# A two-layer gated linear-attention kernel on one core: float32 outs from turned gates and more banks at the tail, an earlier bias product, table load, offset and mask rows at the head

## The edit

At the head the bias product of the q and v weight rows comes first on TensorE and its row is loaded sooner; the table load of ScalarE comes before the third load of x; `x_offset` of item 0 and the weights of k stand sooner on VectorE; the first two mask rows are loaded broadcast from the input and turned into addends by GpSimd; the four embedding loads and the indicators move from ScalarE's queue to SyncE's. In every item `y_neg` is gone: `y_z` subtracts the mean from `y_mv`, and `bn_aggr` waits for the `y_z` that read it. In layer 2 `x_offset` stands sooner in a step. At the tail the gates of items 28 to 31 are turned by TensorE, copied by ScalarE in float32, and multiplied by float32 weights; the outs of items 25 to 31 take five banks in turn; items 30 and 31 have their film scale and shift straight from `y_n` on VectorE, and items 28 and 29 have their shift on GpSimd. The step lists of the tail are reordered.

```diff
-    SCALE_ON_DVE, SHIFT_ON_DVE = LAST - 2, LAST - 4
-    ASIDE = (LAST - 3, LAST - 1)
+    SCALE_ON_DVE, SHIFT_ON_DVE = LAST - 2, LAST - 2
+    LAST_OUTS = LAST - 7
     X_VAR_ON_DVE = 4
     EARLY = 4
-    LATE = LAST - 2
+    LATE = LAST - 4
...
+        gt = [w_raw[0][:, i * N:(i + 1) * N] for i in range(2)]
...
-            return ps_k[:, :] if a.index in ASIDE else ps_eo[:, :]
+            late = (ps_eo[:, :], ps_k[:, :], ps_eq[:, :], ps_y[:, 0:BANK], ps_y[:, BANK:2 * BANK])
+            return late[(a.index - LAST_OUTS) % len(late)] if a.index >= LAST_OUTS else ps_eo[:, :]
...
             def mask_row(a):
 
                 j, p = a.index, a.parity
-                if j == 0:
+                if a.first_two:
+                    sp.dma_start(m_row[p][:, :], mask0_row[a.sequence].partition_broadcast(P)).then_inc(m_row_in[p], 16)
+                    return
+                if j == 2:
                     sp.wait_ge(mask_rows_out, 16 * L)
-                if not a.first_two:
-                    sp.wait_ge(k_neg_ready, j - 1)
+                sp.wait_ge(k_neg_ready, j - 1)
                 sp.dma_start(m_row[p][:, :], mask_dram[a.layer, a.sequence].partition_broadcast(P)).then_inc(m_row_in[p], 16)
...
                 load_column_terms()
                 load_k_weights()
+                load_bias_row()
                 load_masks()
                 load_qv_weights()
-                store_mask_rows()
-                load_bias_rows()
                 mask_row(at(0))
                 mask_row(at(1))
+                load_embedding(0, 0)
+                load_embedding(0, 1)
+                load_embedding(0, 2)
+                load_embedding(0, 3)
+                load_indicators()
+                store_mask_rows()
+                load_out_bias()
                 mask_row(at(2))
                 mask_row(at(3))
...
-            def turned_g_high(a):
-
-                j, p = a.index, a.parity
+            def turned_g(a):
+
+                j = a.index
                 act.wait_ge(g_turned, j - LATE + 1)
-                act.wait_ge(o_done, j - 1)
-                nc.scalar.activation(gt_hi[p][:, :], turned_g_bank(a), ACT.Copy, scale=G_SCALE).then_inc(gt_hi_made, 1)
+                if j - 2 >= LATE:
+                    act.wait_ge(o_done, j - 1)
+                nc.scalar.activation(gt[a.parity], turned_g_bank(a), ACT.Copy, scale=G_SCALE * W_SCALE).then_inc(gt_made, 1)
...
                 load_group(1)
+                exp_table()
                 load_group(2)
                 load_cond()
-                load_embedding(0, 0)
-                load_embedding(0, 1)
-                load_embedding(0, 2)
-                exp_table()
-                load_embedding(0, 3)
-                load_indicators()
                 x_normalise(at(0))
                 load_group(3)
                 load_group(4)
+                turned_z_high(at(0))
+                k_weights_high(0)
+                cond_half_tanh()
+                x_normalise(at(1))
                 load_rows(1)
-                turned_z_high(at(0))
-                cond_half_tanh()
-                k_weights_high(0)
-                x_normalise(at(1))
...
+            def first_mask_rows(a):
+
+                p = a.parity
+                pool.wait_ge(m_row_in[p], 16)
+                pool.tensor_scalar(m_row[p][:, :], m_row[p][:, :], -1.0, MASK0 * QKV_SCALE, ALU.add, ALU.mult)\
+                    .then_inc(m_row_made, 1)
...
-                    last = pool.tensor_scalar(part(y_z[p], t), part(y_n[p], t), y_neg[p][:, t:t + 1],
-                                              y_rstd[p][:, t:t + 1], ALU.add, ALU.mult)
+                    last = pool.tensor_scalar(part(y_z[p], t), part(y_n[p], t), y_mv[p][:, 3 * t:3 * t + 1],
+                                              y_rstd[p][:, t:t + 1], ALU.subtract, ALU.mult)
...
                 x_power(at(0))
                 x_power(at(1))
+                first_mask_rows(at(0))
                 x_power(at(2))
+                first_mask_rows(at(1))
+                x_power(at(3))
                 add_out_bias(at(0))
                 indicators_in_place()
-                x_power(at(3))
                 add_out_bias(at(1))
                 x_variance(at(4))
                 x_power(at(4))
...
-            def turned_g_low(a):
-
-                j, p = a.index, a.parity
-                dve.wait_ge(gt_hi_made, j - LATE + 1)
-                vec.scalar_tensor_tensor(gt_lo[p][:, :], turned_g_bank(a), G_SCALE, gt_hi[p][:, :], ALU.mult, ALU.subtract)\
-                   .then_inc(gt_lo_made, 1)
-
             def k_shift(a):
 
                 j, p = a.index, a.parity
                 dve.wait_ge(k_done, j + 1)
-                dve.wait_ge(m_row_in[p], 8 * (j - p) + 16)
+                if a.first_two:
+                    dve.wait_ge(m_row_made, j + 1)
+                else:
+                    dve.wait_ge(m_row_in[p], 8 * (j - p) + 16)
...
                 dve.wait_ge(y_bn, j + 1)
+                if not a.first_two:
+
+                    dve.wait_ge(y_z_ready, j - 1)
...
-                    dve.wait_ge(y_z_ready, j - 1)
-                vec.tensor_scalar(y_neg[p][:, :], y_mv[p][:, 0:3 * T:3], -1.0, None, ALU.mult)
+                    dve.wait_ge(y_rstd_ready, j - 1)
...
                 if a.index >= SCALE_ON_DVE:
                     j, p = a.index, a.parity
-                    dve.wait_ge(y_z_ready, j + 1)
+                    dve.wait_ge(y_stats_ready, j + 1)
                     dve.wait_ge(film_ab_in[p], 8 * (j - p) + 16)
                     dve.wait_ge(*shifted(j - 2))
-                    film_scale_of(a, vec).then_inc(h_half_late, 1)
+                    for t in range(T):
+                        last = vec.scalar_tensor_tensor(part(h_half[p], t), part(y_n[p], t), y_mv[p][:, 3 * t:3 * t + 1],
+                                                        film_ab[p][:, 0:D], ALU.subtract, ALU.mult)
+                    last.then_inc(h_half_late, 1)
 
             def film_shift(a):
 
                 if a.index >= SHIFT_ON_DVE:
                     j, p = a.index, a.parity
                     dve.wait_ge(*scaled(j))
+                    dve.wait_ge(y_rstd_ready, j + 1)
                     dve.wait_ge(g_ready, j - 1)
-                    film_shift_of(a, vec).then_inc(h_late, 1)
+                    for t in range(T):
+                        last = vec.scalar_tensor_tensor(part(h[p], t), part(h_half[p], t), y_rstd[p][:, t:t + 1],
+                                                        film_ab[p][:, D:2 * D], ALU.mult, ALU.add)
+                    last.then_inc(h_late, 1)
...
                 x_statistics(at(0))
                 x_aggregate(at(0))
                 x_variance(at(0))
+                x_offset(at(0))
                 x_statistics(at(1))
-                x_offset(at(0))
                 mask_rows()
                 x_aggregate(at(1))
                 x_variance(at(1))
+                k_weights(0)
                 x_offset(at(1))
                 x_statistics(at(2))
-                k_weights(0)
                 x_aggregate(at(2))
                 turned_z_low(at(0))
...
+                if s > B + 4:
+                    do(x_offset, item(s, 1))
...
-                film_shift(at(28))
+                gate(at(27))
                 y_variance(at(29))
-                gate(at(27))
+                att_scale(at(30))
                 q_maximum(at(31))
-                att_scale(at(30))
+                g_low(at(27))
                 q_shift(at(31))
-                g_low(at(27))
+                y_sums(at(30))
+                att_scale(at(31))
+                y_divide(at(30))
+                gate(at(28))
+                y_statistics(at(30))
                 residual(at(25))
-                att_scale(at(31))
-                gate(at(28))
-                y_sums(at(30))
-                film_shift(at(29))
-                y_divide(at(30))
-                g_low(at(28))
-                y_statistics(at(30))
+                y_aggregate(at(30))
+                gate(at(29))
+                y_sums(at(31))
+                y_variance(at(30))
+                film_scale(at(30))
+                y_divide(at(31))
+                film_shift(at(30))
+                y_statistics(at(31))
+                y_aggregate(at(31))
+                gate(at(30))
+                y_variance(at(31))
+                film_scale(at(31))
+                film_shift(at(31))
                 residual(at(26))
-                y_sums(at(31))
-                y_aggregate(at(30))
-                y_divide(at(31))
-                y_variance(at(30))
-                y_statistics(at(31))
-                gate(at(29))
-                y_aggregate(at(31))
+                gate(at(31))
                 residual(at(27))
-                y_variance(at(31))
-                g_low(at(29))
-                film_scale(at(30))
-                film_shift(at(30))
-                film_scale(at(31))
-                gate(at(30))
```

(150 more changed lines are left out.)

## The program it belongs to

```python
xn = layernorm(x) * ln_w + ln_b
q = softmax((xn @ Wq + bq).reshape(b, t, h, dh), axis=-1)
k = softmax((xn @ Wk + bk + mask).reshape(b, t, h, dh), axis=1)   # over tokens
v = ((xn @ Wv + bv) * keep).reshape(b, t, h, dh)
att = einsum('bnhd,bnhl->bhdl', k, v)
y = einsum('bnhd,bhdl->bnhl', q, att).reshape(b, t, d)
scale, shift = split(silu(emb) @ W_emb + b_emb, 2)
hh = (layernorm(y) * ln2_w + ln2_b) * (1 + scale) + shift
x = x + silu(hh) @ W_out + b_out
```

## Baseline

| what | value |
|---|---|
| median of 3 runs | 284.26 us (283.45 to 284.73) |
| profiled execution, its own time | 284.62 us |
| span of the profiled execution | 282.6 us |
| TensorE busy | 263.6 us (93%) |
| VectorE busy | 264.9 us (94%) |
| ScalarE busy | 217.9 us (77%) |
| GpSimd busy | 217.1 us (77%) |
| TensorE busy in 0 to 6, 6 to 12, 12 to 18 us | 1.07, 4.99, 5.87 us |
| TensorE busy in 260 to 266, 266 to 272, 272 to 278, 278 to 283 us | 5.25, 2.00, 5.61, 1.24 us |
| granted TensorE clock in 272 to 278 us | 0.72 |

### Profiler output for the unedited kernel

How to read it: one execution, slowest core, us unless ns; L and a number is a source line. 1 busy time by engine, 2 the same in 40 slices (tenths; PEclk the granted TensorE clock), 3 DMA queues, 4 the chain that set the end, 5 groups by cost and what they waited for, 6 DMA issues and landing times.

```text
span 282.6 us, 8947 instructions
## 1 busy us (share of the span) xinstructions
PE 263.6 (93%) x2772; PEld 189.7 (67%) x2772; DVE 264.9 (94%) x872; ACT 217.9 (77%) x497; POOL 217.1 (77%) x294
## 2 busy tenths in 40 slices
PE   3889999999999999999999999999999999999665
PEld 2346767666777577777777767777777777776543
DVE  3679999999999998999999999999999999999983
ACT  1557987886787789887799989999999999797320
POOL 1056589999999999999999888888988886694230
PEclk9999999999999999999999999999999999999979
DMA  6995358974956887566559764595575699977863
GB/s 221 372 336 145 80 129 163 187 124 100 183 115 130 133 132 111 95 132 78 132 124 127 146 119 115 109 154 115 133 119 122 138 164 156 157 166 173 177 187 113
DMA packets 84929, 41.77 MB, mean 148 GB/s; under 512 B 65617, under 2 KB 79121, under 8 KB 84882
## 3 DMA queue, kind: packets, MB, share of 16 engines
q1 hardware_dynamic: 77794, 33.07, 62.1%
q10 hardware_dynamic: 7088, 8.13, 9.4%
HBM read 21.68 MB, written 4.29 MB: 92 GB/s over the span
## 4 chain that ended last, share of the span: by engine, by line
POOL 32%; PE 32%; issue 17%; DVE 8%; DMA 7%; ACT 2%; POOLq 1%; ACTq 0%; DVEq 0%; SPq 0%
PE ps_qv L1777 11%; POOL y_z L892 7%; POOL h_half L240 6%; POOL x_all L923 5%; PE ps_k L1758 5%; POOL h L245 4%; POOL y_rstd L867 4%; PE ps_eo L1812 4%; PE ps_y L1904 4%; POOL x_rstd L858 3%; PE ps_eq L1857 2%; DMA m_row<-mask_rows 2%; DMA x_all<-in_x 2%; DMA mask_rows<-m_add 2%; PE ps_eo L1795 2%
## 5 line engine op out<-in xcount | busy, mean ns | idle before, releaser
L1777 PE MATMUL ps_qv<-w_hi,zt_hi 128*128 128x512 f16 x128 | 48.8, 381 | 0.6 <-DVE q_sub L1273 0.5
L1777 PE MATMUL ps_qv<-w_hi,zt_lo 128*128 128x512 f16 x128 | 48.5, 379 | 0.0
L1777 PE MATMUL ps_qv<-w_lo,zt_hi 128*128 128x512 f16 x128 | 48.5, 379 | 0.0
L923 POOL TENSOR_TENSOR x_all<-x_all,row_b 128x512 f32<-128x512 f32 x32 | 41.2, 1289 | 0.3 <-ACT z L522 0.2
L867 POOL TENSOR_TENSOR y_rstd<-y_ve,neg_half 128x2 f32<-128x2 f32 x32 | 22.5, 703 | 24.0 <-DVE y_ve L1357 24.0
L892 POOL TENSOR_SCALAR y_z<-y_n,y_neg,y_rstd 128x256 f32<-128x256 f32 x64 | 37.3, 591 | 2.9
L240 POOL TENSOR_TENSOR h_half<-y_z,film_ab 128x512 f32<-128x512 f32 x30 | 38.3, 1278 | 0.2
L858 POOL TENSOR_TENSOR x_rstd<-x_ve,neg_half 128x2 f32<-128x2 f32 x32 | 24.1, 753 | 17.7 <-DVE x_ve L235 15.8
L245 POOL TENSOR_TENSOR h<-h_half,film_ab 128x512 f32<-128x512 f32 x28 | 35.8, 1277 | 0.2
L1758 PE MATMUL ps_k<-zt_hi,w_hi 128*128 128x256 f16 x128 | 34.9, 273 | 0.7 <-DMA zt_hi<-z_hi 0.5
L563 ACT ACTIVATE ek<-k_neg,k_neg_max 128x256 f32<-128x256 f32 x64 | 31.9, 501 | 4.5 <-DVE k_neg_max L1228 4.1
(11 more groups left out here) (118 smaller groups left out, 696.9 us busy)
## 6 DMA issues: line engine op xcount, KB each, us to landing
film_ab<-film_rows SPq DMA_DIRECT2D x32, 256.0 KB, 3.5
m_row<-mask_rows SPq DMA_DIRECT2D x32, 128.0 KB, 3.7
out<-x_all SPq DMA_DIRECT2D x16, 256.0 KB, 3.1
x_all<-in_x ACTq DMA_DIRECT2D x6, 512.0 KB, 5.7
wemb<-in_w_emb ACTq DMA_DIRECT2D x8, 256.0 KB, 5.0
x_all<-in_x ACTq DMA_DIRECT2D x4, 256.0 KB, 5.2
w_raw<-in_w_in ACTq DMA_DIRECT2D x1, 768.0 KB, 5.6
w_raw<-in_w_in SPq DMA_DIRECT2D x1, 512.0 KB, 6.6
```

The costliest lines, as they stand in the source:

```text
L923: pool.tensor_tensor(by_token(sequence_of(a)), by_token(sequence_of(a)), row_b[a.layer][:, bo:bo + D].unsqueeze(1).to_broadcast([P, T, D]) ...
L1777: last = mm(part(ps_qv, t, BANK), zz[p][:, (t * C + c) * P:(t * C + c + 1) * P], w[l][:, c * W + D:(c + 1) * W], start=(n == 0), stop=(n = ...
```

## On the chip

New time over old: 1.0815, so slower.

The changed kernel takes 307.34 us (307.29 to 307.67, 4 runs) against 284.41 us for the kernel before beside it: a ratio of 1.0815, 95% interval 1.0787 to 1.0842. The forecast was 277.5 us. It is 23 us slower where 7 us less was expected.

What follows compares the result with a forecast made beforehand. It took TensorE and VectorE as full in the middle and chains of waits as setting the pace at the ends; savings of 2.2 + 4.2 + 0.4 = 6.8 us from 284.26 gave 277.5 us, 8 times in 10 between 274.5 and 280.5.

Steps and rivals of the forecast that it cites:

- the removal of `y_neg`: In every item VectorE no longer makes the negated mean; counted within the 0.4 us for the middle.
- the middle: Between the two ends: y_neg goes from VectorE, x_offset comes sooner in the second layer; 0.4 us saved, as TensorE is full.
- The head: Start of the kernel: mask rows loaded straight from input, bias product run while TensorE idles; 2.2 us saved.
- The tail: Last y_ve to last residual: 11.2 us becomes 6.2, 5.0 less; 4.2 us saved after an allowance of 0.8.
- float32 outs: Tail, last piece of the new chain: four outs in place of twelve, estimated at 1.8 us.
- queueing and a low clock: Tail: 0.8 us taken off the saving for queueing and a low clock under the float32 outs.
- The stated way to a slower kernel: Every item: bn_aggr waits for GpSimd's y_z, stalling VectorE 0.3 us in 32 items; 9.6 us back, 287.1 us; slower 0.03.

## Looking back

### Why the prediction was wrong

**The main cause is one operation code.** The changed kernel has GpSimd make `y_z`, the normalised y, by subtracting the mean where the kernel before adds a negated copy of it, `y_neg`. GpSimd's `tensor_scalar` over 128x256 float32 takes 570 to 591 ns when it adds a per-partition scalar and multiplies by another, and 1227 ns when it subtracts the first. With the subtraction in place the changed kernel took 307.34 us; with add in its place and nothing else changed, so that the mean is added, it took 275.81 us. The same word put alone into the kernel before took it from 284.15 to 315.69 us. Both ways it is worth 31.5 us. The prediction read the removal of `y_neg` as a plain saving of a small VectorE operation, worth 0.4 us with the rest of the middle. It took no price for the new form of `y_z`, for which the trace had no row: all its `y_z` rows are add then multiply. That is the step that failed: a term put at nothing, which measured 31.5 us.

**Why 32 items turn it into 31.5 us.** The prediction named TensorE and VectorE as the full engines in the middle. GpSimd was nearly as full in the first layer. The kernel before in two stretches, one in each layer (from and to, length, GpSimd's busy us and number of instructions, granted clock, DMA share, GB/s):

```profile
60.00:140.00 80.00, 76.85 (x108) 1.00 0.66 121
140.00:260.00 120.00, 99.59 (x122) 1.00 0.78 138
```

That is 96% of the first stretch and 83% of the second. In the steady part of the first layer GpSimd's turn for an item grew from 7.42 to 8.88 us, by 1.46: its two `y_z` are 1.33 us longer (2.42 to 2.43 against 1.09 to 1.10), and with them `h_half` went from 1.28 to 1.72 us, while `x_ve` took 0.19 where it had taken 0.51. In the second layer its turn grew from 7.57 to 8.28 us, by 0.71: the same 1.33 us and 0.32 of a longer `x_ve`, less the 0.90 us that GpSimd had idled before each `y_rstd`, which come to 0.75. Over the whole kernel an item takes 8.46 us in place of 7.56. Thirty-one items at 0.90 us are 28 us; 1.7 more are lost behind the last `k_neg` (VectorE's first step on an item's k product), and the 3.1 and 3.6 us gained at the ends leave 23. On VectorE the loss shows as a wait for GpSimd's `x_rstd`, 0.8 us before and 16.8 after, and as 11.0 us more in its own `z_lo`. With the subtraction alone in the kernel before that wait is 6.9 us, and VectorE's `y_neg` and `z_lo` took 15.5 and 6.6 us more; from 170 to 230 us it was busy for all of the 60.00 us, beside GpSimd's 58.06. How much of the 31.5 us goes over GpSimd's queue and how much over VectorE's longer operations, no run separates; that the one operation in `y_z` sets off both is shown by changing it alone.

**The head was right, with a size too small.** The prediction took 2.2 us for mask rows loaded straight from the input and a bias product done sooner. Both waits of VectorE that it named, 1.79 us for the bias product and 1.60 for the mask row, are gone from these two operations, though one of 1.97 us now stands ahead of the k weights. The first `k_neg` started 18.73 - 15.60 = 3.1 us sooner, and 2.7 us sooner in the run with `y_neg` put back.

**The tail was right in kind, with the chain sized too short.** The prediction saw 11.2 us from the last `y_ve` (the variance of the last item's y) to the last residual shrink to 6.2. In the changed kernel with `y_neg` put back and added it is 272.16 - 264.52 = 7.6 us. This is the chain there (start us, us, what):

```profile
264.62 0.06 DVE y_ve L1378
...
266.63 0.61 ACT ps_g L645
...
267.26 0.70 DVE z L1412
...
268.01 0.66 PE ps_qv L1760 x4
268.67 1.73 PE ps_eo L1874 x8
270.39 1.74 PE ps_k L1874 x8
...
272.16 0.69 DVE x_all L1429
```

The single pieces are near the estimates (float32 outs 1.74 us against 1.8). What was left out of the 6.2 us is that the out of item 30 stands ahead of the out of item 31 on TensorE: the last copied gate was there at 269.30, and its out began at 270.39, 1.1 us later. The prediction had allowed 0.8 us for queueing and a low clock together. The granted clock stayed at 1.00, that is 2.4 GHz, from 260 to 272 us, so the low clock did not come, and the queueing alone was larger than the allowance. The end was 3.7 us shorter in place of 4.2.

**The sum of the rest came out close, in part by luck.** The kernel that the forecast of 277.5 us had in mind, without `y_neg` and with a `y_z` no dearer than before, is the changed kernel with addition for subtraction: 275.81 us, 1.7 us below the forecast. Its span of 273.7 us, against 282.6, splits into 3.1 us saved up to the first `k_neg`, 2.4 from there to the last `k_neg` (at 247.7 us), 0.2 lost up to the last `y_ve` (at 262.8) and 3.6 saved behind it. The prediction had 2.2, 0.4 and 4.2, so the middle without the subtraction was sized far too small: leaving out `y_neg` alone was worth 1.4 us. The kernel with `y_neg` put back took 277.17 us, but that it lies on the forecast is chance, as it still makes the operation whose removal the forecast had counted.

**The stated way to a slower kernel was not the one that came.** It was that VectorE's aggregation of the y statistics, `bn_aggr`, would wait for GpSimd's `y_z` of two items before and so stall VectorE for 9.6 us in all. VectorE idled 0.0 us before it in the changed kernel, although `y_z` was slow. The prediction named the right pair of engines, and a wait as the cause where a duration was.

The Trainium skill, page "GPSIMD Engine Reference", section "4.1 Engine selection", puts elementwise work with two tensor inputs at about half VectorE's speed and calls one-input work on GpSimd roughly line rate. For two inputs this case agrees: in the kernel before, `h_half` over 128x512 took 1278 ns on GpSimd and 688 on VectorE. For one input there is not one price here: 128x256 took 570 ns with add then multiply and 1227 ns with a subtraction, which for each element of a partition (4.8 ns) is dearer than the two-input addition, 1289 ns for 128x512 (2.5 ns). The measurement decides.

### What to carry to other kernels

Before an operation on GpSimd is changed in its arithmetic, even by the sign of one scalar, take the duration of the new form from a trace; a negated copy made once on 128x2 (1.4 us over the whole kernel) was far cheaper than a subtraction in a 128x256 operation (31.5 us). Read every engine's load in each stretch, not over the span: GpSimd had 77% of the span here and 96% of the stretch from 60 to 140 us. A change that has gains and a hidden loss is best taken apart one word at a time: one word away from the kernel that lost 23 us lay one of 275.8 us, and with `y_neg` made and added, which computes the same, one of 277.2.

### What was not expected of the hardware

The price of the scalar form depends on the operation in it: 1227 ns for 128x256 with a subtraction, in the first or the second place, against 570 to 591 ns with an addition. In the form with two tensors no such gap shows: the subtraction for `w_lo` took 1162 ns on 128x512 (two instructions, float16 out), the addition of `row_b` 1298 (float32 out).

While GpSimd was held longer, operations of VectorE grew as well. `z_lo`, in the kernel before, in the kernel with the subtraction alone, and in the changed kernel:

```profile
L1202 DVE SCALAR_TENSOR_TENSOR z_lo<-z,z_hi 128x512 f16<-128x512 f32 x28 | 21.1, 755 | 0.0
```

```profile
L1202 DVE SCALAR_TENSOR_TENSOR z_lo<-z,z_hi 128x512 f16<-128x512 f32 x28 | 27.7, 988 | 0.0
```

```profile
L1224 DVE SCALAR_TENSOR_TENSOR z_lo<-z,z_hi 128x512 f16<-128x512 f32 x28 | 32.1, 1146 | 0.0
```

In the kernel with the subtraction alone, VectorE's `y_neg` on 128x2 had a mean of 752 ns where it had been 268. Operations of the two engines that overlap there end one after the other: GpSimd's addition of `row_b` ends at 210.38 us, VectorE's `z_lo`, started at 209.94, at 210.93, GpSimd's `h_half`, started at 210.34 and 1.72 us long in place of 1.28, at 212.06, and VectorE's `y_neg`, started at 211.25, at 212.08. The Trainium skill, page "GPSIMD Engine Reference", section "8. Key points", says that GpSimd shares its SBUF interfaces with VectorE and contends with VectorE instructions that have two SBUF inputs or run in a 2-port mode. `z_lo` has two SBUF inputs, and its growth agrees with that. `y_neg` has one, and no run here shows in which mode it ran, nor takes the port apart from the rest. What inside GpSimd makes the subtraction slow, no run here shows.
